# A graph layer's edge loop: where the z products of two halves ahead stand in TensorE's order

### Which function is being tuned?

```python
h = jnp.maximum(_layernorm(x, axis=-1), 0.0)
msg_in = jnp.concatenate([h[src], h[dst], e], axis=-1)          # 128 + 128 + 64
messages = jax.nn.silu(msg_in @ w1 + b1) @ w2 + b2
gates = jax.nn.sigmoid(msg_in @ wg + bg)
messages = messages * gates
agg = jax.ops.segment_sum(messages, dst, num_segments=n)
deg = jax.ops.segment_sum(jnp.ones((dst.shape[0],), h.dtype), dst, num_segments=n)
agg = agg / jnp.maximum(deg, 1.0)[:, None]
out = x + jax.nn.silu(jnp.concatenate([h, agg], axis=-1) @ wu + bu)
```

### What does the change do?

In every half TensorE does z of the half two ahead right behind the transposes, ahead of the sums of the half before and of w2. Before, z stood last in the half, behind w2, but for one half near the end.

```diff
@@ -1089,13 +1089,11 @@
                         if p in UPDATE_AT:
                             pe.wait_ge(msg_done, p)
                             update_pe(pe, UPDATE_AT[p])
-                        if p == HALVES - 3:
+                        if p + 2 < HALVES:
                             z_products(p + 2)
                         if p > 0:
                             add_messages(p - 1)
                         w2_products(p)
-                        if p < HALVES - 3:
-                            z_products(p + 2)
                     add_messages(HALVES - 1)
                     pe.wait_ge(sums_done, CHUNKS)
                     degrees_pe(pe, LAST_GROUP)
```

### Where does the old version spend its time?

How to read it: one execution, slowest core, us unless ns; L and a number is a source line. 1 busy time by engine, 2 the same in 40 slices (tenths; PEclk the granted TensorE clock), 3 DMA queues, 4 the chain that set the end, 5 groups by cost and what they waited for, 6 DMA issues and landing times.

```text
span 1972.4 us, 46803 instructions
## 1 busy us (share of the span) xinstructions
PE 1813.3 (92%) x12257; PEld 1619.1 (82%) x12257; DVE 1529.1 (78%) x2486; ACT 676.9 (34%) x845; POOL 1437.9 (73%) x1529
## 2 busy tenths in 40 slices
PE   7899999999999989899999889999989999999997
PEld 6699989879888878888888778888878888888886
DVE  7588888778778778777777777777877777777876
ACT  4333333333333333333333333333333333333332
POOL 0777777777777777777777777777777777777774
PEclk9899999999999999999999999999999999999999
DMA  9766667666666666666666666666766666666663
GB/s 267 244 173 180 178 173 185 171 170 175 169 170 174 175 172 177 171 170 171 174 169 174 170 170 168 176 172 167 181 171 172 172 174 170 175 169 171 173 170 103
DMA packets 159666, 345.46 MB, mean 175 GB/s; under 512 B 40838, under 2 KB 85444, under 8 KB 159396
## 3 DMA queue, kind: packets, MB, share of 16 engines
q0 software_dynamic: 72720, 198.67, 38.9%
q1 hardware_dynamic: 79204, 139.81, 26.3%
q10 hardware_dynamic: 7472, 3.94, 0.8%
HBM read 326.26 MB, written 16.00 MB: 174 GB/s over the span
## 4 chain that ended last, share of the span: by engine, by line
POOL 51%; issue 19%; PE 11%; DMA 7%; DVE 5%; SPq 5%; ACTq 2%; ACT 1%; POOLq 0%; DVEq 0%
POOL gath L777 51%; DMA gath<-src_table,idx 5%; PE zp L1036 4%; SPq L700 2%; PE mp L1059 2%; DVE zp L908 2%; PE sum_p L1073 2%; PE mp L1051 1%; PE zp L488 1%; DMA lhs<-in_dst_rows 1%; ACTq L700 1%; ACTq L690 1%; PE mp L482 1%; SPq L690 1%; DMA dst_table<-sig 1%
## 5 line engine op out<-in xcount | busy, mean ns | idle before, releaser
L777 POOL DMA_INDIRECT gath<-src_table,idx x1515 | 1435.4, 947 | 510.8 <-issue 450.4
L1036 PE MATMUL zp<-rhs,lhs 128*128 128x256 f32 x3126 | 745.3, 382 | 4.4 <-DMA rhs<-dst_table 4.4
L908 DVE TENSOR_TENSOR zp<-zp,gath 128x1024 f32<-128x1024 f32 (+1 forms) x391 | 468.4, 1198 | 288.6 <-DMA gath<-src_table,idx 248.2
L1036 PEld LDWEIGHTS zp<-rhs,lhs 128*128 128x128 f32 x3126 | 568.9, 192 | 66.7 <-DMA rhs<-dst_table 4.6
L821 ACT COPY aT<-mp 128x512 f32<-128x512 f32 x391 | 228.7, 585 | 943.5 <-PE mp L1051 878.9
L829 ACT ACTIVATE sig<-zp 128x1024 f32<-128x1024 f32 x391 | 400.0, 1023 | 281.3 <-DVE zp L908 243.1
L1059 PEld LDWEIGHTS mp<-w_square,aT 128*128 128x128 f32 x3126 | 416.3, 194 | 10.2
L1059 PE MATMUL mp<-w_square,aT 128*128 128x128 f32 x3126 | 415.9, 276 | 0.0
L1073 PE MATMUL sum_p<-hot,msgs 128*128 128x64 f32 x3126 | 394.6, 269 | 1.1 <-DVE msgs L931 1.0
L1073 PEld LDWEIGHTS sum_p<-hot,msgs 128*128 128x128 f32 x3126 | 380.8, 192 | 2.0 <-DVE msgs L931 1.7
L1051 PE MATMUL mp<-ident,acts 128*128 128x128 f32 x1563 | 244.6, 279 | 81.9 <-DVE acts L921 80.2
(11 more groups left out here) (92 smaller groups left out, 352.4 us busy)
## 6 DMA issues: line engine op xcount, KB each, us to landing
lhs<-in_dst_rows SPq DMA_DIRECT2D x196, 256.0 KB
lhs<-in_e_ch SPq DMA_DIRECT2D x196, 256.0 KB
direct<-src_table ACTq DMA_DIRECT2D x3072, 1.0 KB
direct<-src_table SPq DMA_DIRECT2D x3072, 1.0 KB
gath<-src_table,idx POOLq DMA_INDIRECT x1515
rhs<-dst_table SPq DMA_DIRECT2D x196, 64.0 KB
src_table<-gath SPq DMA_DIRECT2D x12, 512.0 KB, 3.7
dst_table<-sig SPq DMA_DIRECT2D x6, 512.0 KB, 5.1
```

The costliest lines, as they stand in the source:

```text
L777: return pool.indirect_dma_start(out=to, out_offset=None, in_=table[:, :], in_offset=bass.IndirectOffsetOnAxis(ap=index, axis=0))
L908: last = nc.vector.tensor_tensor(z[:, 0:n, :], z[:, 0:n, :], gath[c % RING][:, tiles[0]:tiles[0] + n, :], ALU.add)
L1036: last = nc.tensor.matmul(zp[b][:, i * 2 * D:(i + 1) * 2 * D], lhs[c % 2][:, t * P:(t + 1) * P], rhs[c % 2][:, :], start=(i % 2 == 0), sto ...
```

### What were the times without the change?

| | before |
|---|---|
| time, median of 3 runs | 1972.9 us (1971.54 to 1973.34) |
| profiled execution, time / span | 1974.25 us / 1972.4 us |
| granted TensorE clock, mean | 0.99 |
| TensorE (PE) busy | 1813.3 us, 92% |
| TensorE weight load (PEld) busy | 1619.1 us, 82% |
| VectorE (DVE) busy | 1529.1 us, 78% |
| GpSimd (POOL) busy | 1437.9 us, 73% |
| ScalarE (ACT) busy | 676.9 us, 34% |

### What was predicted before the run?

The gathers' pace (about 1886 us) was to give way to a serial ring through TensorE and VectorE: 391 halves at 5.85 us, about 2290 us, plus 87 us outside and some 10 us for node updates, 2385 us (2320 to 2440).

### What happened to the run time?

The edit cost 22.3% of the run time.

| | before | after |
|---|---|---|
| time, median | 1972.66 us (4 runs, 1971.54 to 1973.34) | 2411.63 us (4 runs, 2410.49 to 2418.36) |
| ratio, 95% interval | | 1.2234 [1.2214, 1.2254] |
| profiled execution, span | 1972.4 us | 2416.5 us |
| granted TensorE clock, mean | 0.99 | 0.991 |
| PE busy | 92% | 76% |

A forecast was written before the change was run, and what follows sets the result against it.

The forecast's parts named there:

- the ring: One half, transposes to next transposes: 0.49 to product, z 1.73, sums to w2 end 2.33, then 1.38; 5.93 us.
- The gathers set the pace before: GpSimd in the kernel before: 1515 gathers, 1.245 us each, about 1886 of 1972.9 us, 4.8 us per half.
- The pace changes hands, 5.85 us per half: Loop of 391 halves: the serial ring, 5.85 us in the mean, replaces the gathers' 4.8; about 2290 for 1886 us.
- The step between the two: Halves without the count: said to be some 0.15 us shorter than the 5.93 us of the others.
- The terms outside the ring: Outside the 391 halves' 2290 us: 87 us outside the loop and some 10 us for the node updates.
- The sums: TensorE's sums, called earlier in the changed order: said to give nothing back, since the ring doesn't wait for them.
- The strongest way to the other side: VectorE's gate and product of different halves overlap; period under 4.8 us, time stays 1972 us; within 0.2% given 0.04.

### Why was the prediction right, and where its terms missed?

2385 us was said, with 2320 to 2440 us; 2411.6 us was measured. The forecast's direction and its mechanism held; three terms of its sum were off, in part against each other, and one side remark was wrong.

**The main cause.** In a half TensorE makes transposes, z (the products two halves ahead), sums and w2 (the products with the second weights); VectorE makes the gate (messages times gates) and the product (z times its sigmoid, which the transposes read). With z moved ahead, TensorE has nothing left to do between the end of w2 of one half and the transposes of the next. VectorE's order has the gate, which needs w2, ahead of the product, which the transposes need, so in every half TensorE waits while gate and product run one behind the other after w2's end, and w2, gate, product, transposes, z and sums form one ring: 1.38 us in the timeline, 547.3 us over the execution, where the kernel before waited 81.9 us. This ring is what makes the changed kernel 439 us slower. With VectorE doing the product first, and TensorE's order left as changed, the kernel took 1973.9 us; the kernel before took 1971.1 us beside it, and 1971.2 us with the product first. That shows the ring through the gate to be the cause of the whole loss. With one of z's four tiles put back behind w2 the wait fell to 0.97 us per half and the time to 2238.7 us: the loss follows the part of the 1.38 us that nothing fills. The Trainium skill, "PSUM — Partial Sum Buffer", section "Engine vs sequencer instructions", says that VectorE's queue is strictly first in, first out and that matmuls start and complete in program order; the trace agrees: the gate waits 361.8 us for w2 while the product behind it, which doesn't need w2, waits too, in one half for 2.27 us after its input was ready.

**The gathers set the pace before.** The prediction read this from 1515 gathers 1.245 us apart, some 4.8 us per half, and it held: before, a gather never waited over 0.3 us for a free buffer. It is also why less waiting on TensorE and VectorE brings nothing here: with the product first in the kernel before, TensorE's wait ahead of the transposes fell from 81.9 to 40.7 us and the gate's for w2 from 44.1 to 2.0 us, and the time stayed at 1971.2 us. With z early and the product first the gathers set the pace again, but with little to spare: two halves of TensorE took 4.17 and 5.02 us, 4.60 us in the mean, and VectorE waited 16.7 us for gathered rows, where it waited 248.2 us in the kernel before.

**The pace changes hands, 5.85 us per half.** The prediction added up one half of the ring: transposes, z, sums, w2, gate and product. Measured: 5.93 us in the halves with the two short products of the counts, exactly its sum, 5.71 us in those without, and 5.82 us in the mean. The step between the two was sized at 0.15 us, from no row, and is 0.22 us; over 391 halves the ring was put 12 us too high.

**The terms outside the ring.** The prediction gave 10 us to the node updates, from no row. In the trace 36 of the 391 halves are longer than 6.05 us, all of them at a node product or update or within three halves of one; they add 41 us to the 2276 us that 391 times 5.82 us give. This is the term that was mis-sized the most. One update shows where the time goes: the half whose transposes start at 1115.72 us takes 7.55 us, 1.62 more than its 5.93. The node product takes 0.89 us of TensorE, and VectorE's share of the update stands ahead of the gate, so that the wait ahead of the next transposes is 2.10 us in place of 1.38. Some of it is the clock: in the next half (transposes at 1123.27 us) z took 3.23 us in place of 1.89, at a granted clock of 0.50 from 1125 to 1127 us. Six updates are followed by such a z. What is left of 2411.6 us, 95 us, was put at 87 us, so the sum was 31 and 8 us too low here and 12 us too high in the ring: 27 us in all. That the forecast came within 27 us is thus in part luck: the ring's excess hid a share of the two shortfalls.

**The sums.** The prediction called the sums earlier and said that they give nothing back. That was a slip: behind z they come 1.73 us later. VectorE's wait for them rose from 45.7 to 462.7 us, most of it for that reason. The conclusion stood, since the ring waits for w2: with the sums back ahead of z that wait fell to 135.5 us and the time was 2476.9 us, no better. It stood narrowly: in the changed kernel, where the one-hot columns and the addition of the window's sums stand ahead of the gate, the gate still waited 0.22 us for w2 behind them. By that row, sums later by more than 0.22 us would have lengthened the ring there; this was not run.

**The strongest way to the other side** was slack that lets gate and product of different halves overlap. There was none in the order as written; it appears once the product stands ahead of the gate, and then the time was 1973.9 us, near the 1972 us that the prediction gave for that case.

### What carries over to other kernels?

Work that looks as if it only waits its turn at the end of a loop may be what covers another engine's latency; before it is moved, ask what its engine does in the time it leaves, and follow the ring to the next instruction in that engine's order. Where an engine works in a fixed order, an operation with a late input (here the gate) must not stand ahead of one whose inputs are ready and on which another engine waits. The two orders belong together: here z early kept the time only with the product first (1973.9 against 2411.6 us), z late with either (1971.1 and 1971.2 us).

### What did the runs show of the hardware?

With z early and the sums put back ahead of it, TensorE's granted clock fell to 0.50 of 2.4 GHz, the 1.2 GHz level, in single halves, in the midst of unbroken matmuls: at full clock from 1055.20 to 1056.00 us, at 0.50 from 1057.20 to 1059.20, at full clock again from 1060.00. The Trainium skill, "TensorE: Matmul & The Clock Gate", section "What's actually happening", has a gate that passes half of the clock's pulses or all, by how busy the engine has recently been; the two levels agree with these rows (0.50 and 1.00). Ahead of the fall stood 1.38 us of idle time, as in every half of that kernel, and 1.56 us of transposes and sums; z then took 3.60 us in place of 1.95. At least 37 of its 391 halves had such a z, and its mean clock was 0.970. The changed kernel had the same 1.38 us in every half, six such halves, all right behind a node update with 2.10 us of idle time, and a mean clock of 0.991. So a loop with a gap of 1.38 us in every half lost 74 us of clock over the execution in one order and 22 us in the other; what of the order of the work decides was not tried. Nor is it shown that the gap is what costs the clock: the kernel before with the product first stood idle for 40.7 us in all ahead of the transposes, and its mean clock was 0.987.
